# Two mixture-of-experts layers: order and owner of the weight lows, and the place of the slot weights

**Profiler page.** How to read it: one execution, slowest core, us unless ns; L and a number is a source line. 1 busy time by engine, 2 the same in 40 slices (tenths; PEclk the granted TensorE clock), 3 DMA queues, 4 the chain that set the end, 5 groups by cost and what they waited for, 6 DMA issues and landing times. The chain is left out here.

```text
span 1685.6 us, 29002 instructions
## 1 busy us (share of the span) xinstructions
PE 1440.1 (85%) x9778; PEld 1182.1 (70%) x9778; DVE 1191.4 (71%) x2507; ACT 1018.1 (60%) x2460; POOL 947.5 (56%) x925
## 2 busy tenths in 40 slices
PE   4678999999999999599999997279998959899981
PEld 3556777777777776589999997145555528888881
DVE  2566776676666666556999996499889933657775
ACT  2666565565565565126787876377777724457773
POOL 3786454444444445026999995057768740258871
PEclk9899999999999999689999999579999976989996
DMA  4100000000000000355656562444333402136664
GB/s 137 34 30 7 26 8 8 1 8 8 2 7 8 2 1 1 120 200 189 234 202 237 202 235 108 148 145 164 116 129 127 138 2 74 63 131 227 225 207 162
DMA packets 53828, 171.60 MB, mean 102 GB/s; under 512 B 13546, under 2 KB 22708, under 8 KB 45236
## 3 DMA queue, kind: packets, MB, share of 16 engines
q1 hardware_dynamic: 44852, 145.63, 24.0%
q0 software_dynamic: 8832, 24.13, 4.6%
HBM read 151.12 MB, written 18.61 MB: 101 GB/s over the span
## 5 line engine op out<-in xcount | busy, mean ns | idle before, releaser
L300 POOL TENSOR_TENSOR a_pexp<-a_pexp,a_rsum 128x384 f32<-128x384 f32 (+1 forms) x320 | 246.1, 787 | 282.7 <-DVE a_rsum L501 282.7
L1524 PE MATMUL m_ps<-m_xT,m_w1s 128*128 128x256 f32 x1848 | 278.7, 288 | 15.6 <-DVE m_w1s L857 8.8
L393 ACT ACTIVATE a_pexp<-a_ps,a_nmax 128x384 f32<-128x384 f32 (+1 forms) x320 | 181.2, 567 | 175.2 <-DVE a_nmax L497 174.9
L1542 PE MATMUL m_ps<-m_w2s,m_hs 128*128 128x256 f32 x1848 | 271.8, 283 | 3.6 <-DVE m_hs L1362 1.8
L1524 PEld LDWEIGHTS m_ps<-m_xT,m_w1s 128*128 128x128 f32 x1848 | 244.6, 192 | 20.7 <-DVE m_w1s L857 11.7
L1542 PEld LDWEIGHTS m_ps<-m_w2s,m_hs 128*128 128x128 f32 x1848 | 240.0, 189 | 6.8 <-issue 1.8
L497 DVE TENSOR_REDUCE a_nmax<-a_ps 128x1 f32<-128x384 f32 (+1 forms) x320 | 154.1, 523 | 69.7 <-PE a_ps L591 68.5
L1764 POOL TENSOR_TENSOR s_hc<-s_h,s_bc_rows 128x1024 f32<-128x1024 f32 x64 | 151.1, 2362 | 80.6 <-DVE s_h L2006 77.4
L990 POOL DMA_INDIRECT m_xrow<-table,m_row_from x92 | 104.2, 1132 | 152.1 <-DVE m_row_from L1276 129.0
L2006 DVE TENSOR_TENSOR_SCAN s_h<-s_dps,s_inp 128x512 f32<-128x512 f32 x128 | 149.0, 1205 | 0.0
L607 PE MATMUL a_ps<-a_ident,a_pexp 128*128 128x128 f32 x896 | 145.6, 275 | 3.4 <-ACT a_pT L255 3.0
(11 more groups left out here) (332 smaller groups left out, 3426.4 us busy)
## 6 DMA issues: line engine op xcount, KB each, us to landing
s_bc_rows<-s_bc_table SPq DMA_DIRECT2D x64, 512.0 KB, 3.7
m_w<-in_down SPq DMA_DIRECT2D x29, 1024.0 KB, 7.0
m_w<-in_up SPq DMA_DIRECT2D x23, 1024.0 KB
m_w<-in_up SPq DMA_DIRECT2D x24, 512.0 KB
m_w<-in_down SPq DMA_DIRECT2D x24, 512.0 KB
m_w<-results SPq DMA_DIRECT2D x4, 1024.0 KB, 7.9
m_fin<-results SPq DMA_DIRECT2D x4, 1024.0 KB, 7.8
tokens<-in_x SPq DMA_DIRECT2D x8, 256.0 KB, 7.1
```

The source lines that it names most:

```text
L300: nc.gpsimd.tensor_tensor(pexp[:, r, 0:n], pexp[:, r, 0:n], rsum[:, r:r + 1].to_broadcast([128, n]), ALU.mult).then_inc(normed, 1)
L393: nc.scalar.activation(pexp[:, r, 0:n], ps_s[score_bank(u)][:, 0:n], ACT.Exp, bias=nmax[:, r:r + 1], accum_out=sums[:, r:r + 1]).then_inc( ...
L1524: last = nc.tensor.matmul(ps_hid[ft % RING], w1s[wb][wp][:, k, ft * 128:(ft + 1) * 128], xT[:, j % 2, xp, k, :], start=(k == 0 and wp == 0 ...
L1542: last = nc.tensor.matmul(ps_y[j % 2][:, s, :], hs[hp][:, ft % RING, s * 128:(s + 1) * 128], w2s[wb][wp][:, ft, :], start=(ft == 0 and s = ...
```

**Timings so far.**

| what | value |
|---|---|
| time, median of 3 | 1682.97 us |
| profiled execution: its time, its span | 1687.91 us, 1685.6 us |
| granted TensorE clock, mean over the span | 0.929 |
| busy, share of span: TensorE, VectorE, ScalarE, GpSimd | 85%, 71%, 60%, 56% |
| 1390 to 1470 us (shared tiles): TensorE busy, granted clock | 73.94 of 80 us, 0.83 |
| 1470 to 1490 us (last shared, first routed tiles): TensorE busy, clock | 15.82 of 20 us, 0.66 |
| 1600 to 1640 us (routed tiles): TensorE, VectorE, ScalarE, GpSimd busy | 36.02, 28.37, 31.43, 32.56 of 40 us |
| same stretch: granted clock | 1.00 |
| 720 to 1000 us (first expert layer): TensorE busy, clock | 273.87 of 280 us, 0.99 |

**Task.**

```python
def _L1_ffn_ref(x, Wg, Wu, Wd, W1, W2):        # x: 2048 tokens x 256; Wu: 8 x 256 x 512
    xt = x.reshape(T, D)
    probs = jax.nn.softmax(xt @ Wg, axis=-1)
    topv, topi = jax.lax.top_k(probs, 2)
    topv = topv / jnp.sum(topv, axis=-1, keepdims=True)
    cw = jnp.zeros((T, E), x.dtype).at[jnp.arange(T)[:, None], topi].set(topv)
    h = _gelu(jnp.einsum('td,edf->tef', xt, Wu))
    y = jnp.einsum('tef,efd->ted', h, Wd)
    moe = jnp.einsum('ted,te->td', y, cw)
    shared = _gelu(xt @ W1) @ W2
    return (shared + moe).reshape(B, S, D)
```

**Modification.** VectorE's step makes its weight low before it splits the rows of a later tile, where it did so after. In the second layer (FT == 4) the fourth chunk's low is made by GpSimd for every second weight set and by VectorE for the others, and the counts that others wait for follow. TensorE's products that sort the slot weights move from step 1 of tile 7, the last shared one, to step 2 of tile 8, the first routed one, and VectorE's reading of them to step 3 of tile 8.

```diff
-    on_dve = lambda c: c in (0, 1, 2) if FT == 4 else c in (0, 3, 6)
+    on_dve = lambda n, c: c < 3 or n % 2 == 0 if FT == 4 else c in (0, 3, 6)
...
-    DVE_LOWS = sum(map(on_dve, range(FT)))
-    POOL_LOWS = FT - DVE_LOWS
-    pool_lows_to = lambda c: sum(not on_dve(m) for m in range(c + 1))
-    dve_lows_to = lambda c: sum(on_dve(m) for m in range(c + 1))
+    lows_to = lambda n, c, dve: sum(on_dve(i % 2, m) == dve for i in range(-2, n + 1) for m in range(FT if i < n else c + 1))
...
                     e = sp.value_load(te[0:1, j:j + 1], min_val=0, max_val=w_up.shape[0] - 1)
-                    sp.wait_ge(w_low_pool, (n + 1) * POOL_LOWS)
-                    sp.wait_ge(w_low_dve, (n + 1) * DVE_LOWS)
+                    sp.wait_ge(w_low_pool, lows_to(n - 2, FT - 1, False))
+                    sp.wait_ge(w_low_dve, lows_to(n - 2, FT - 1, True))
...
-                    if (j, ft) == (7, 3):
+                    if (j, ft) == (TILES_SHARED, 3):
                         weights_of_slots()
...
-                        if rows_at(j, ft) is not None:
-                            split_x(rows_at(j, ft))
                         if shared:
                             routing_step(j, ft)
                         elif (j, ft) == (0, 6):
                             weights_of_slots()
                         if b_down is not None and ft == FT - 1 and j < TT:
                             add_constant(j)
-                        if on_dve(ft) and new_weights(j + 1):
+                        if new_weights(j + 1) and on_dve(weights_of(j + 1)[0], ft):
                             n, half, wb = weights_of(j + 1)
                             dve.wait_ge(w_high, n * FT + ft + 1)
                             make_low(nc.vector.tensor_tensor, wb, ft, w_low_dve)
+                        if rows_at(j, ft) is not None:
+                            split_x(rows_at(j, ft))
...
-                        if (j, ft) == ((7, 1) if shared else (0, 4)):
+                        if (j, ft) == ((TILES_SHARED, 2) if shared else (0, 4)):
                             weights_by_slot()
```

More of the change, by code:

```diff
@@ L849, in low_ready @@
         def low_ready(eng, n, c):
[L851 to L854, removed]
+            eng.wait_ge(w_low_dve if on_dve(n, c) else w_low_pool, lows_to(n, c, on_dve(n, c)))
         def make_low(op, wb, c, done):
@@ L963, in low_part @@
                     n, half, wb = weights_of(j)
-                    if not on_dve(c):
+                    if not on_dve(n, c):
                         pool.wait_ge(w_high, n * FT + c + 1)
@@ L1367, in _ @@
                 dve.sem_inc(xT_split, 2)
-                dve.sem_inc(w_low_pool, 2 * POOL_LOWS)
-                dve.sem_inc(w_low_dve, 2 * DVE_LOWS)
+                dve.sem_inc(w_low_pool, lows_to(-1, FT - 1, False))
+                dve.sem_inc(w_low_dve, lows_to(-1, FT - 1, True))
                 if not shared:
@@ L1390, in _ @@
                     dve.wait_ge(w_high, c + 1)
-                    make_low(nc.vector.tensor_tensor, 0, c, w_low_dve if on_dve(c) else w_low_pool)
+                    make_low(nc.vector.tensor_tensor, 0, c, w_low_dve if on_dve(0, c) else w_low_pool)
                 if shared:
```

**Forecast.** TensorE was taken to be on the path in the second expert layer, with nothing else running ahead of it. Removing its stalls, 9.5 plus 12 us, gave 21.5 us: 1682.97 - 21.5 = about 1661.5 us, range 1654 to 1670.

**Effect.** The edit saved 1.4% of the run time.

The changed kernel takes 1659.59 us (median of 4 runs, 1655.51 to 1664.02) where the kernel before took 1682.97 us: 23.4 us less, a ratio of 0.9856 with a 95% interval of 0.9824 to 0.9888. The profiled execution took 1655.51 us with a span of 1653.8 us.

A forecast was written before the change was run, and what follows sets the result against it.

The forecast's parts named there:

- The stall in the last shared tile: Second expert layer: TensorE's 5.21 us wait for GpSimd's digits and the slow 32 products go with the move, 9.5 us.
- what is given back: First routed tile: its row split, now behind a weight low, holds TensorE a little, less about 1 us.
- The price of the 32 products at full clock: Slot-weight products: 24 like products ran in 2.75 us, so 32 cost about 3.7 us instead of 7.06.
- The routed tiles: Second expert layer: with the third chunk's low ahead of the row split, TensorE's waits there shrink by 12 us.
- The half: Routed tiles: about half of 6.3 us idle at the same line with no releaser shown goes, besides the 8.8 us.
- the reordering alone might only make GpSimd the limit: Routed tiles: GpSimd has only issue gaps; giving every second fourth low to VectorE takes 1.3 us off it in two tiles.
- the room that was read from its 28 busy us of 40: Routed tiles: VectorE, busy only 28 of 40 us, can take every second fourth low.
- The strongest way to the other side: GpSimd's digits come later, the 5.21 us wait returns in routed tiles, eleven VectorE lows join the path: about 1690 us; slower 0.03.
- the first expert layer: First expert layer: no such wait of TensorE is seen, so no gain is expected there.

**Why the prediction was right.**

The forecast was 1661.5 us, 21.5 us less; measured were 1659.59 us, 23.4 us less. The main cause is that in 20 of the 23 routed tiles of the second expert layer TensorE waited 0.66 us for a weight low that VectorE made behind a row split. The change takes this wait away, and it also takes work from GpSimd, which would otherwise have become the limit at nearly the same pace. With both parts, and the products of the slot weights left in their old place, the kernel took 1667.9 us; with the reordering alone it took 1680.8, and with GpSimd's relief alone 1681.28. The rest came from the move of these products, which alone gave 1676.12 us; the kernel before took 1683.27 beside these runs.

The stretches below run from the row numbers on VectorE to the last activation of the second expert layer: 185.4 us before and 162.6 after.

- The stall in the last shared tile was forecast to give 9.5 us: 5.2 for the wait, 3.4 for the clock in the 32 products, 2 for the groups behind them, less 1 that is given back (the terms add up to 9.6). With that move alone the stretch shrank by 8.1 us. The wait for GpSimd's digits (5.21 us) and the lowered clock of the 32 products (7.06 against 3.67 us) went as forecast. The term that was too small is what is given back: TensorE stood 1.12 us for the row split and then 0.90 us for a low. Its reason was not right either. The row split was to come late because it stands behind a weight low now, but the 1.12 us appeared with the old order; and the 0.90 us came from a VectorE low that took 2.83 us instead of 0.68 beside GpSimd's product for the digits, which the forecast did not count. In the full change the two waits were 1.04 and 0.31 us, but some groups behind the products ran at a lowered clock (1.63 and 1.36 us instead of 0.95 and 0.87).
- The price of the 32 products at full clock, 3.7 us, was taken from 24 products that took 2.75 us. Those have 46 columns and the 32 have 92, and no reason was given why the columns should not count. It came out right: 0.115 us for each product in both.
- The routed tiles were forecast to give 12 us: 8.8 us of waits that named VectorE's low and half of 6.3 us of idle time with no releaser shown at the same line. With the reordering and GpSimd's relief, and without the move, the stretch shrank by 15.6 us. The half was the mis-sized term: seven of the nine idle gaps without a releaser are 0.66 or 0.69 us, one in a tile, at the same product as the named ones. It was one wait, which the trace named in some tiles and not in others. In the changed kernel 1.4 us of the 15.1 are left.
- The two errors go in opposite directions, 1.4 us too much for the stall and 3.6 too little for the tiles, and the parts together gave 0.9 us less than apart (22.8 against 23.7 us of the stretch). That the sum lies 2 us from the measured time is in part luck.
- The forecast said that the reordering alone might only make GpSimd the limit. That is what happened: with it alone a tile took 6.99 us instead of 7.05, GpSimd went from low to low without idle time, and its late low stretched VectorE's next low from 0.68 to 1.34 us. When GpSimd was relieved in another way, by one gather less in a tile, a tile took 6.33 us with all fourth lows still on GpSimd. So what counts is how long GpSimd's round takes, and not which of its work is taken away.
- VectorE had the room that was read from its 28 busy us of 40: it is busy 32.71 of 40 us in a stretch of routed tiles now, and TensorE 40 of 40.
- The strongest way to the other side, that GpSimd would be late with the digits and the wait return in the routed tiles, did not occur: they were ready at 1464.95 us and asked for at 1469.89.
- In the first expert layer nothing was expected. There the stretch from the first to the last hidden activation is 278.7 us before and 277.6 after.

**What to carry to other kernels.**

When a wait is taken away, ask for every other engine how long its own work for one round takes, gaps and all. Here GpSimd's 6.99 us stood right behind the 7.05 that VectorE's order allowed: the reordering alone shortened the stretch by 2.4 us and GpSimd's relief alone by 2.3, both together by 15.6. An engine without idle time is not by that the limit: in the kernel before, GpSimd went from low to low in 7.04 us with nothing but issue gaps, and yet with every second of its lows given away a tile stayed at 7.06 us. An equal idle gap once per round at one line is likely one wait, whether or not the trace names its releaser in every round. Work whose result is needed late can stand later, where its inputs have long been there: a wait of 5.21 us, with the clock that the waiting engine lost by it, cost 8.1.

**What the runs showed of the hardware that was not expected.**

VectorE's weight lows, which read both operands from SBUF, and GpSimd's instructions hold each other up where they overlap, and by much. With the reordering alone, VectorE's low took 1.34 us instead of 0.68 where it began while GpSimd's low was running; beside GpSimd's 3.00 us product for the digits, one took 2.22 us (1463.27 to 1465.49 in the changed kernel), so that it ended 0.54 us behind GpSimd's. The Trainium skill ("SBUF — State Buffer", section "Who interferes with whom") says that a VectorE instruction with two SBUF inputs contends with a GpSimd instruction that reads SBUF, and that the later one is blocked; the trace agrees, by these 1.34 and 2.22 us.

The other way round, with the reordering alone, GpSimd's issue of a gather took 1.25 us instead of 0.96, and that of a scatter 1.40 instead of 0.97, where it began while a VectorE low was running. Issues that began ahead of the low kept their length, 0.95 to 0.97 us. The row split, which reads one operand from PSUM, did nothing of the kind: an issue that began 0.42 us into it took 0.95 us. By the unstretched lengths GpSimd's round would take about 6.3 us (an estimate: 4.98 us for a low, one gather and two scatters in a run that left out one of a tile's two gathers, 1561.11 to 1566.09, and about 1.3 us for the second gather), and it took 6.99 us when it ran late. So a lag may keep itself up; that is argued from these lengths, and no run sets it apart.

The clock behind the 32 products is not the same in both kernels that run them in the first routed tile. It fell for some 3 us in the changed kernel (granted clock 0.54 from 1473.5 to 1477 us) and stayed at 1.00 when the move of these products was the only change, though TensorE ran without a wait ahead of them in both (from 1466.9 and 1472.8 us on). What decides this is open.
